# A fused attention and RWKV block on eight cores: maxima turned in two groups, w_qk on ScalarE's queue, new orders of the steps

### Which function is being tuned?

```python
h = layernorm(x)
q, k, v = split(h @ c_attn_w + c_attn_b)
scores = where(causal, q @ k.T / sqrt(16), lowest)          # per head
attn = softmax(scores)
# heads 0, 1, 2: attn times 1.6 on keys of the 1st, 2nd, last third, and normalised again
x = x + (attn @ v) @ c_proj_w + c_proj_b
y = layernorm(x)
y_prev = y shifted by one token, zeros first
xr, xk = mu_r * y + (1 - mu_r) * y_prev, mu_k * y + (1 - mu_k) * y_prev
out = x + sigmoid(xr @ W_r.T) * (square(relu(xk @ W_k.T)) @ W_v.T)
```

### Which lines change?

Three things change. The transposes of the negated maxima of tiles 2 and 3 are gathered in two steps of two groups of heads each, instead of four steps of one group, and VectorE's adds with them. The w_qk load is issued by ScalarE's queue behind `columns`, and the weight is stored so that each of the two issues has 128 rows of 2 KB instead of 256 of 1 KB. The four orders and the banks are new.

```diff
 PE_STEPS = """
-    warm0.0-7 hT0@0 warm1.0-1 hT1@1 warm2.0-1 qk0.3@2 qk0.1@3 qk0.2@4 hT2@5 qk0.0@6
-    max1.4@7|max1.6@0|max1.5@1|max1.7@2 max1.1@3|max1.0@5|max1.2@4|max1.3@6 qk1.1@2 qk1.0@7 qk1.3@5 qk1.2@0
-    max0.3@2|max0.0@4|max0.1@7|max0.2@6 turn1.0@5 turn1.1@3 v1@1 max2.13@0|max2.4@2|max2.7@3
...
-    max3.1@1|max3.10@7|max3.11@3 max2.6@2|max2.8@0 pv0.0@5 pv1.0@1 pv0.1 pv1.1 pv0.2 pv1.2 pv0.3 pv1.3 turn2.1@2
-    turn3.1@3 turn2.3@0 turn2.0@7 heads0.0@4 turn2.2@5 exp2.1@1|exp2.2@2|exp2.0@7 max3.15@6|max3.2@5|exp2.8@0
...
+    warm0.0-7 hT0@0 warm1.0-1 hT1@1 warm2.0-1 qk0.0@2 qk0.2@3 qk0.3@4 hT2@5 qk0.1@6
+    max1.1@7|max1.3@0|max1.2@1|max1.0@2 max0.2@3|max0.0@4|max0.1@5|max0.3@6 qk1.3@0 qk1.1@2 v1@6 qk1.0@0
+    max1.5@7|max1.4@1|max1.6@2|max1.7@4 max3.11@6|max3.12@5|max3.10@0 turn0.0@3 turn1.0@7 v0@1 qk1.2@0 turn1.1@2
...
+    max3.5@6|max3.2@3|max3.4@5 turn2.1@7 turn2.0@1 pv1.0@2 pv0.0@7 pv1.1 pv0.1 pv1.2 pv0.2 pv1.3 pv0.3
+    max3.7@0|exp2.8@3|exp2.6@1|exp2.1@5 max3.9@6|exp2.4@2|exp2.2@7|exp2.7@4 turn3.0@3 heads0.0@0 heads1.0@5
...
 DVE_STEPS = """
-    lnh0 lnh1 h0 h1 lnh2 rows0 h2 qk0.2-3 qk0.0-1 max1.7 max1.4 max1.0 max1.6 max1.2-3 max1.1 max1.5 max0.3 add1.1
...
-    max3.9 add2.1 add2.0 max3.12 add2.2-3 norm0 add3.1 max3.2 max3.15 max3.8 add3.0 norm1 add3.2 max3.13 lny0
-    max3.14 y0 add3.3 lny1 y1 mixr0 norm2 norm3 mixr1 mixk1 lny2 lny3 y2 y3 mixk2 mixr2 diff3 mixk3 out1.0 out0.0
-    out2.0 out3.1 out3.0"""
+    lnh0 lnh1 h0 h1 rows0 lnh2 h2 qk0.0-1 qk0.4-5 qk0.2-3 max1.3 max1.0 max0.3 max1.1-2 max0.0-2 max1.5 max1.4
...
+    add2.0 max3.4-5 max3.13 max3.7 max3.9 add3.0 norm0 norm1 max3.8 max3.15 add3.1 lny0 y0 lny1 y1 mixr0 norm2 norm3
+    diff1 mixk1 lny2 mixr1 y2 lny3 mixk2 y3 out0.0 diff3 mixk3 out1.0 out2.0 out3.1 out3.0"""
...
-    TURNS = [1, 2, 4, 4]
-    HEADS_FROM = [[0]] * (NT - 1) + [[0, NG - 1]]
+    TURNS = [1, 2, 2, 2]
+    HEADS_FROM = [[0], [0], [0], [0, 3]]
...
-            for i in reversed(range(NF)):
-                sp.dma_start(wqk_sb[:, i].rearrange("p n s q -> p n (s q)"), w_qk[i].rearrange("n p c -> p n c"))\
-                    .then_inc(wqk_loaded[i], 16)
             sp.dma_start(wv_sb[:], w_v).then_inc(wv_loaded, 16)
...
         def _(act):
             act.dma_start(columns_sb[:], columns).then_inc(columns_loaded, 16)
+            for i in reversed(range(NF)):
+                act.dma_start(wqk_sb[:, i].rearrange("p n s q -> p (n s q)"), w_qk[i]).then_inc(wqk_loaded[i], 16)
             act.wait_ge(zeroed, 1)
```

More of the change, by code:

```diff
@@ L11 @@
 PE_STEPS = """
-    warm0.0-7 hT0@0 warm1.0-1 hT1@1 warm2.0-1 qk0.3@2 qk0.1@3 qk0.2@4 hT2@5 qk0.0@6
-    max1.4@7|max1.6@0|max1.5@1|max1.7@2 max1.1@3|max1.0@5|max1.2@4|max1.3@6 qk1.1@2 qk1.0@7 qk1.3@5 qk1.2@0
-    max0.3@2|max0.0@4|max0.1@7|max0.2@6 turn1.0@5 turn1.1@3 v1@1 max2.13@0|max2.4@2|max2.7@3
-    max2.1@4|max3.3@5|exp1.0@1 v0@6 turn0.0@1 max3.0@7|exp1.3@3|exp1.6@4|exp1.1@5 max2.3@6|max3.5@0|exp1.2@2
-    max2.12@1|max2.14@4|exp0.3@5|exp0.1@7 max3.7@3|max2.5@0|exp0.2@2|exp1.4@6 max2.9@1|max3.4@5
@@ L17 @@
-    max3.6@4|exp0.0@0|exp1.7@6 max2.11@3|max2.2@2|max2.0@1|exp1.5@7 max2.15@5|max2.10@0|max3.9@4|max3.12@6
-    max3.1@1|max3.10@7|max3.11@3 max2.6@2|max2.8@0 pv0.0@5 pv1.0@1 pv0.1 pv1.1 pv0.2 pv1.2 pv0.3 pv1.3 turn2.1@2
-    turn3.1@3 turn2.3@0 turn2.0@7 heads0.0@4 turn2.2@5 exp2.1@1|exp2.2@2|exp2.0@7 max3.15@6|max3.2@5|exp2.8@0
-    max3.8@4|exp2.6@1|exp2.9@3 exp3.4@7|exp2.7@0|exp3.6@5 attnT0@6 turn3.0@1 heads1.0@4 exp3.2@2|exp2.11@3|exp3.1@1
-    max3.13@0|exp2.4@6|exp2.3@4 turn3.2@7 attnT1@1 proj0@3 max3.14@7|exp2.5@4|exp3.3@6|exp3.0@0
@@ L22 @@
[L22 to L25, removed]
-ACT_STEPS = """
[L27 to L31, removed]
@@ L32 @@
-DVE_STEPS = """
-    lnh0 lnh1 h0 h1 lnh2 rows0 h2 qk0.2-3 qk0.0-1 max1.7 max1.4 max1.0 max1.6 max1.2-3 max1.1 max1.5 max0.3 add1.1
-    max0.0 add1.0 max0.2 max0.1 max2.7 max2.1 max3.3 max2.13 max2.4 add0.0 max3.0 max3.5 max2.3 max2.12 max2.14
-    max2.5 max3.7 max2.9 max3.4 max3.6 max2.0 max2.11 max2.2 max2.10 max2.15 max3.1 max2.6 max3.11 max2.8 max3.10
-    max3.9 add2.1 add2.0 max3.12 add2.2-3 norm0 add3.1 max3.2 max3.15 max3.8 add3.0 norm1 add3.2 max3.13 lny0
-    max3.14 y0 add3.3 lny1 y1 mixr0 norm2 norm3 mixr1 mixk1 lny2 lny3 y2 y3 mixk2 mixr2 diff3 mixk3 out1.0 out0.0
-    out2.0 out3.1 out3.0"""
+    warm0.0-7 hT0@0 warm1.0-1 hT1@1 warm2.0-1 qk0.0@2 qk0.2@3 qk0.3@4 hT2@5 qk0.1@6
@@ new lines @@
+    max1.1@7|max1.3@0|max1.2@1|max1.0@2 max0.2@3|max0.0@4|max0.1@5|max0.3@6 qk1.3@0 qk1.1@2 v1@6 qk1.0@0
+    max1.5@7|max1.4@1|max1.6@2|max1.7@4 max3.11@6|max3.12@5|max3.10@0 turn0.0@3 turn1.0@7 v0@1 qk1.2@0 turn1.1@2
+    max3.14@7|max2.8@4|exp1.3@1|exp1.1@6 max2.9@5|max2.12@0 max3.1@3|exp0.0@1|exp0.2@4 max2.0@2|max2.14@6|exp0.1@0
+    max2.2@5|max2.7@1 exp1.5@7|exp1.2@6|exp0.3@0 max2.13@2|max2.11@4 max2.4@1|max2.10@3 max2.5@7|exp1.7@5|exp1.4@0
+    max2.1@4|max2.15@6|exp1.6@2 max2.6@3|max3.3@7|exp1.0@5 max2.3@1|max3.6@0|max3.13@4|max3.0@2
@@ new lines @@
+    max3.5@6|max3.2@3|max3.4@5 turn2.1@7 turn2.0@1 pv1.0@2 pv0.0@7 pv1.1 pv0.1 pv1.2 pv0.2 pv1.3 pv0.3
+    max3.7@0|exp2.8@3|exp2.6@1|exp2.1@5 max3.9@6|exp2.4@2|exp2.2@7|exp2.7@4 turn3.0@3 heads0.0@0 heads1.0@5
+    max3.8@1|exp3.1@6|exp2.10@4|exp2.3@3 attnT0@7 max3.15@0|exp2.0@2|exp3.2@5 exp3.6@4|exp3.0@1|exp3.7@7|exp3.5@3
+    turn3.1@6 attnT1@0 proj0@2 exp2.5@5|exp3.4@7|exp3.15@6|exp3.14@0 exp3.10@3|exp3.9@2|exp3.3@1 proj1@4 yT0@7
+    exp3.12@0|exp2.9@1|exp2.11@5 exp3.13@4|exp3.8@6|exp3.11@7 pv2.0@2 pv3.0@1 pv2.1 pv3.1 pv2.2 pv3.2 pv2.3 pv3.3@7
@@ new lines @@
+    heads2.0@5 heads3.0@0 heads3.1 yT1@3 attnT2@6 r0@4 proj2@2 k1@1 attnT3@7 k0@5 proj3@3 yT2@0 r1@6 w0@2 w1@1 yT3@7
+    k2@5 r2@4 k3@3 w2@0 r3@6 w3.1@7 w3@2"""
+ACT_STEPS = """
+    hT0 hT1 qk0.6-7 hT2 qk1.6-7 qk1.2-3 v1 qk1.0-1 v0 qk1.4-5 exp1.3 exp1.1 exp0.0-2 exp1.5 exp0.3 exp1.2 exp1.7
+    exp1.4 exp1.6 exp1.0 heads1.0 heads0.0 exp2.8 exp2.1 exp2.6-7 exp2.2 exp2.4 exp2.10 attnT0 exp2.3 exp3.1 exp2.0
+    exp3.2 exp3.7 attnT1 exp3.5 exp3.0 exp3.6 exp3.4 exp3.14 exp3.3 exp2.5 exp3.15 yT0 exp3.9 exp2.9 exp3.11 exp2.11
+    exp3.12 exp3.10 exp3.8 exp3.13 heads2.0 heads3.0-1 yT1 attnT2 relu1 attnT3 sq1 relu0 r0 sq0 yT2 r1 yT3 relu2 sq2
+    relu3 sq3 r2 r3"""
@@ new lines @@
+DVE_STEPS = """
+    lnh0 lnh1 h0 h1 rows0 lnh2 h2 qk0.0-1 qk0.4-5 qk0.2-3 max1.3 max1.0 max0.3 max1.1-2 max0.0-2 max1.5 max1.4
+    max3.10 max1.6 add1.0 max1.7 max3.11-12 add0.0 max2.8 add1.1 max2.12 max2.9 max3.14 max2.14 max2.0 max2.7 max3.1
+    max2.2 max2.11 max2.13 max2.10 max2.5 max2.4 max2.1 max2.15 max2.6 max3.3 max2.3 max3.0 add2.1 max3.6 max3.2
+    add2.0 max3.4-5 max3.13 max3.7 max3.9 add3.0 norm0 norm1 max3.8 max3.15 add3.1 lny0 y0 lny1 y1 mixr0 norm2 norm3
+    diff1 mixk1 lny2 mixr1 y2 lny3 mixk2 y3 out0.0 diff3 mixk3 out1.0 out2.0 out3.1 out3.0"""
@@ L39 @@
 POOL_STEPS = """
-    causal0 rsh0 rsh1 focus0 rsh2 mask1.1 v0 mask1.0 xb0 mask0.2 mask0.0 mask1.2 mask0.1 mask0.3 mask1.3 xb1 mask2.0
-    v1 rsy0 mask3.0 diff0 mask2.1-2 mask3.1-2 rsy1 mask2.3 mask3.3 mixk0 diff1 rsy2 rsy3 diff2 mixr3"""
+    causal0 rsh0 rsh1 focus0 rsh2 v0 mask0.1 mask0.0 mask0.3 mask1.2 mask1.1 mask1.0 mask0.2 mask1.3 xb0 v1 rsy0
+    mask3.1 mask2.0 mask3.0 diff0 mixk0 mask2.1 rsy1 mask2.2 mask3.2 mask2.3 mask3.3 xb1 rsy2 diff2 rsy3 mixr2 mixr3"""
 def steps(text):
@@ L811, in by_tile @@
     def by_tile(w):
-        return np.ascontiguousarray(w.reshape(D // P, P, 2, D // P, P).transpose(3, 0, 1, 2, 4).reshape(D // P, D // P, P, 2 * P))
+        return np.ascontiguousarray(w.reshape(D // P, P, 2, D // P, P).transpose(3, 1, 0, 2, 4).reshape(D // P, P, 2 * D))
     def by_half(b):
```

### Where does the old version spend its time?

One profiled execution on the slowest core, in us unless ns is written; L12 is line 12 of the kernel. 1 busy time (PEld: TensorE's weight loads), 2 busy tenths in 40 slices (PEclk: granted clock), 3 DMA queues, 4 the chain that ended last, 5 costly groups with the idle time before them and its releaser, 6 DMA issues.

```text
span 81.3 us, 2514 instructions; the slowest of 8 cores (79.3 to 81.3 us)
## 1 busy us (share of the span) xinstructions
PE 75.2 (92%) x980; PEld 64.4 (79%) x980; DVE 55.8 (69%) x212; ACT 40.0 (49%) x84; POOL 27.2 (33%) x59
## 2 busy tenths in 40 slices
PE   1969999999999999999999999999999999997940
PEld 1959888687878877976999897889999789885830
DVE  3867432799899887999978636960072869299570
ACT  3301156059222285940238899897936310725510
POOL 5547300000000008999500005736894303524000
PEclk9999999999999999999999999999999999999999
DMA  0659992000000000000000000000000000000232
GB/s 11 183 114 260 295 313 118 0 0 12 0 0 0 0 0 8 0 0 0 8 4 0 8 4 0 8 4 0 8 0 8 0 0 0 0 0 0 73 129 65
DMA packets 2700, 3.32 MB, mean 41 GB/s; under 512 B 384, under 2 KB 2304, under 8 KB 2688
## 3 DMA queue, kind: packets, MB, share of 16 engines
q1 hardware_dynamic: 2544, 3.15, 13.1%
q10 hardware_dynamic: 144, 0.01, 0.1%
HBM read 2.63 MB, written 0.52 MB: 39 GB/s over the span
## 4 chain that ended last, share of the span: by engine, by line
PE 80%; DVE 7%; DMA 4%; ACT 2%; issue 1%; POOL 1%; SPq 0%; DVEq 0%
PE psum L379 17%; PE psum L363 16%; PE psum L449 11%; PE psum L416 10%; PE psum L474 5%; DMA x_sb<-x 4%; PE psum L426 4%; PE psum L492 4%; DVE mixed_in L685 3%; PE psum L437 3%; PE psum L502 2%; PE psum L399 2%; PE psum L407 2%; PE psum L458 2%; PE psum L465 2%
## 5 line engine op out<-in xcount | busy, mean ns | idle before, releaser
L648 DVE CUSTOM_DVE_ANT_0 masked_scores<-psum,causal 128x512 bf16<-128x512 f32 (+3 forms) x64 | 27.2, 486 | 2.2 <-PE psum L363 2.0
L544 ACT ACTIVATE probs<-psum 128x512 f32<-128x512 f32 x40 | 21.3, 606 | 6.5 <-PE psum L379 6.2
L777 POOL TENSOR_SCALAR_AFFINE_SELECT probs<-probs 128x512 f32<-128x512 f32 x16 | 9.9, 639 | 33.2 <-ACT probs L544 33.2
L363 PE MATMUL psum<-qk 32*128 32x256 f32 (+3 forms) x128 | 19.0, 452 | 0.0
L379 PE MATMUL psum<-qk 32*128 32x128 f32 x320 | 18.2, 281 | 0.0
L379 PEld LDWEIGHTS psum<-qk 32*128 32x128 f32 x320 | 16.6, 186 | 1.4 <-DVE neg_max L648 0.6
L363 PEld LDWEIGHTS psum<-qk 32*128 32x128 f32 x128 | 9.4, 184 | 3.0 <-issue 1.2
L449 PE MATMUL psum<-probs,values 128*32 128x128 f32 x320 | 9.3, 274 | 0.0
L449 PEld LDWEIGHTS psum<-probs,values 128*32 128x32 f32 x320 | 8.5, 110 | 0.8 <-POOL probs L777 0.5
L416 PE MATMUL psum<-hT,wqk_sb 128*128 128x256 f32 x32 | 8.3, 413 | 0.0
L531 ACT ACTIVATE qk<-psum,columns_sb,own 128x256 f32<-128x256 f32 x12 | 5.8, 571 | 5.0 <-PE psum L416 5.0
(11 more groups left out here) (69 smaller groups left out, 89.6 us busy)
## 6 DMA issues: line engine op xcount, KB each, us to landing
wmix_sb<-w_mix SPq DMA_DIRECT2D x1, 768.0 KB, 8.4
wqk_sb<-w_qk SPq DMA_DIRECT2D x2, 256.0 KB, 6.5
out<-out_sb SPq DMA_DIRECT2D x3, 128.0 KB, 1.9
x_sb<-x SPq DMA_DIRECT2D x2, 128.0 KB, 3.1
x_sb<-x SPq DMA_DIRECT2D x1, 256.0 KB, 5.1
wv_sb<-w_v SPq DMA_DIRECT2D x1, 256.0 KB, 7.2
wproj_sb<-w_proj SPq DMA_DIRECT2D x1, 256.0 KB, 7.0
bv_sb<-b_v SPq DMA_DIRECT2D x1, 128.0 KB, 7.0
```

Of the source, the lines that this page charges most:

```text
L363: return pe.matmul(ps[:, n * w:(n + 1) * w], qk_by_group[row_group(j), 0, g, tile(t)], qk_by_group[row_group(j), 1, g, 0:w], start=True, s ...
L544: act.activation(probs[:, t % 2, first:first + S], bank_of(step, t, c)[:], ACT.Exp, scale=SCALE)\
L648: dve.tensor_tensor_reduce(masked_scores[:, done % 4, 0:w], bank_of(step, t, c)[:, e * w:(e + 1) * w], causal[:, S - w:S], -1.0, -NEVER, A ...
L777: pool.affine_select(out=diagonal, in_=diagonal, compare_op=ALU.is_ge, fill=0.0, base=0, pattern=[[0, GH], [1, P]], channel_multiplier=-1) ...
```

### How fast was the old version?

| | before |
|---|---|
| time, median of 3 runs (lowest to highest) | 82.33 us (81.91 to 82.71) |
| profiled execution: its own time | 83.04 us |
| profiled execution: span of the slowest core | 81.3 us |
| spans of the eight cores | 79.3 to 81.3 us |
| granted TensorE clock | 1.00 on six cores, 0.991 and 0.994 on two |
| busy: TensorE, VectorE, ScalarE, GpSimd | 75.2, 55.8, 40.0, 27.2 us |
| DMA packets | 2700, 3.32 MB |
| w_qk: two issues of 256 KB, time to landing | 6.5 us (median) |

### What was predicted before the run?

TensorE was taken to bound the kernel, busy 75.2 of 81.3 us. Head +0.2, fewer adds -0.4, new order -0.2 and tail 0 took 82.33 to 81.9 us, range 80.6 to 83.2.

### Faster or slower?

The kernel now needs 2.2% more time.

The changed kernel takes 84.16 us (median of 4, 83.69 to 84.44). Its ratio to the kernel before is 1.022, with a 95% interval of 1.013 to 1.031: slower by 1.3% to 3.1%. The prediction was 81.9 us with a range to 83.2.

A forecast was written before the change was run, and what follows sets the result against it.

The forecast's parts named there:

- w_qk would hold x back: Start of the kernel: w_qk, loading beside x, makes x's second tile land 0.25 to 0.7 us later.
- the head: Start, up to the first products with w_qk: later x, less what earlier weights give, sums to +0.2 us.
- The load of w_qk is hardly what is waited for: Start: first products wait for ScalarE's copy of hT, so issuing w_qk earlier gives at most 0.2 us.
- The middle: Between first products and last projection: fewer, wider VectorE adds give -0.4 us, the changed order of work -0.2 us.
- fewer adds: Eight VectorE adds become four wider ones, saving about 0.8 us of VectorE; perhaps half reaches TensorE: -0.4 us.
- the new order: Order hides the exponentials' wait for two groups' heads, puts v earlier, mixes last tiles differently: -0.2 us, uncertain.
- The tail: Behind the last projection: diff, mix and gate latencies keep their lengths, 0 us.
- The way to a slower kernel: x held back by a full 0.8 us plus a 0.4 us stall: 83.5 us; slower by over 1% had chance 0.23.
- a stall from the coarser turns: Gathering the maxima in fewer, larger steps adds a 0.4 us stall, counted only in the 83.5 us case.

### Why was the prediction wrong?

The main cause of the loss is the w_qk load, issued beside x instead of behind it. Done alone on the kernel before, it gave 84.15 us instead of 82.33 (ratio 1.017, 1.007 to 1.027). Taken back from the changed kernel, with the two parts loaded in the order of their use, it left a ratio to before of 0.994 (0.986 to 1.002), where the whole change had 1.022 (1.013 to 1.031). It costs in two ways: x lands later, and TensorE, left waiting, runs its first products at a slow rate on some cores. The second is the larger.

**That w_qk would hold x back was forecast; the size was not.** The prediction had the second tile of x land 0.25 to 0.7 us later and booked +0.2 us for the head. On average over eight cores the middle one of x's three landings came 4.1 us after issue instead of 2.7, so 1.4 us later and not 0.25 to 0.7, and the third load's 6.9 instead of 4.7; the first product with w_qk started 0.86 us later on average (7.95 to 8.81 us). The prediction counted only 64 to 128 KB of w_qk ahead of the second tile, at an unchanged rate of DMA. But the load ran beside all of x, and the rate fell too: from 2 to 3 us the eight cores moved 121 to 248 GB/s (mean 177), where before they moved 244 to 267 (mean 254). With w_qk back behind x it was 218 to 261 again. Why less is moved while both loads run is open. The Trainium skill, "DMA: Bandwidth & Descriptors", under "Queues, rings and completion order", states that each DMA engine goes round-robin between the queues for which it has work. By that rule x, which had the engines to itself ahead of w_qk, shares them from the moment ScalarE issues; the later landings agree. Rows of 2 KB are not to blame by themselves: behind x on SyncE's queue, with the part used first loaded first, they measured 0.997 (0.990 to 1.004) of before, and rows of 1 KB 0.994. Two things were not taken apart: whether rows of 1 KB beside x would delay it less, and whether it matters that SyncE issues w_v and what follows 1 us earlier once w_qk is off its queue.

**The step that failed outright is the one left out: TensorE's rate in the head.** The sum had no term for it. A late x leaves TensorE without work behind its warming products, the products of the identity that it starts with. On two cores it idled 1.7 to 1.9 us, and then the granted clock stood at 0.65 to 0.67 from 8 to 10 us and at 0.50, 1.2 GHz, from 10 to 12: the first twelve records with w_qk took 4.25 and 4.34 us instead of 2.86. On two more the record stayed at 1.00, but the rate had never risen from the slow one at which TensorE starts: up to the products with w_qk no product of the identity took less than 418 ns, where the other six cores had some of 275 ns. There the twelve took 3.43 and 3.68 us. These four were the longest of the eight cores, and the metric takes the longest. With four more products of the identity ahead of the first transposes, x no earlier and the first product even 0.24 us later, the kernel took 82.91 us (ratio 1.008, 1.003 to 1.013) in place of 84.16. So about 1.2 of the 1.8 us are the slow rate; the other 0.6 is the bare delay, less what the new orders gain. The granted clocks of all undisturbed executions say the same of its first form. A mean of 0.979 over a core's span, as on the two cores with the dip, stands for 3 of 32 cores of the changed kernel, for none of 48 with four more products, and for none of 160 of the kernel before. The Trainium skill, "TensorE: Matmul & The Clock Gate", Part 1, states that TensorE's clock is halved unless the engine has been busy recently, and warns that the recorded clock events have been observed to be unreliable. The trace agrees with both: a clock of 0.50 that follows the idle stretch, and slow products (1.06 us for four records that took 0.61 elsewhere) under a recorded 1.00.

**"The load of w_qk is hardly what is waited for" was read from one core.** It held on the slowest core of before, whose first product followed the copy of hT by 0.23 us. On six of the eight cores of before the chain went through w_qk's landing, which held the first product by 0.2 to 0.6 us. That opened a second loss: the new order begins with the part of w_qk that is loaded second, which the diff shows and the prediction passed over. With the load put back exactly as it was, the changed kernel did not recover but took 84.6 us (ratio 1.026, 1.012 to 1.040): the first product started at 9.39 us on average, waiting for its weights. Loading the other part first was worth 3.2% there (ratio 0.994, first product at 8.02 us). On ScalarE's queue the same swap gave 1.012 against 1.022, with intervals that overlap, so that a gain is not shown; with the swap, no core's first product waited for w_qk in the profiled execution, and it still started at 9.44 us on average, behind a late x.

**The middle came out as booked.** -0.6 us was booked for fewer adds (-0.4) and the new order (-0.2). From the first product with w_qk to the products of tile 2 with the values, a core needed 46.8 us before (54.70 - 7.92) and 46.1 us with the new orders and the load in its old place (53.69 - 7.62), both on core 5, at full rate: -0.7 us. VectorE's adds for tiles 2 and 3 were eight of 0.289 us and are four of 0.420, which saves 0.6 us, not the 0.8 that was estimated from 0.35 us, a mean over all widths. These are the rows of VectorE, by shape, of the kernel before and then of the changed one:

```profile
L656 DVE TENSOR_TENSOR qk<-psum,qk 128x128 f32<-128x128 f32 x8 | 2.2, 289 | 2.5 <-PE psum L437 2.5
L656 DVE TENSOR_TENSOR qk<-psum,qk 128x256 f32<-128x256 f32 x2 | 0.8, 420 | 0.0
```

```profile
L653 DVE TENSOR_TENSOR qk<-psum,qk 128x256 f32<-128x256 f32 x6 | 2.5, 420 | 1.0 <-PE psum L432 1.0
```

How much of the 0.7 us comes from the adds and how much from the order was not tried.

**The tail was booked as 0 and grew by 0.2 us**: from the products of tile 2 to the end of the span cores needed 25.0 to 25.3 us before and 25.4 after. Both together are -0.7 + 0.2 = -0.5 us, which agrees with the 0.994 measured with the load behind x; the interval of that ratio, 0.986 to 1.002, does not exclude that there is no gain.

**The way to a slower kernel was half right.** The prediction named a late x and a stall from the coarser turns, and gave 83.5 us for both. The late x came; the stall did not show (the middle got shorter), and the slow rate, which was not named, took its place.

### What carries over to other kernels?

A load issued on a second queue is not free: here it delayed what the first queue was loading by 1.4 to 2.2 us. Issue first what the chain waits for first, in the sequence in which the order of the work uses it, and when one of the two is changed, check the other. In a head that waits for DMA, look at the durations of TensorE's first records on every core, not only at the recorded clock: here a first product that came 0.9 us later was followed by a slow rate that cost another 1.2 us in the time of the slowest core, and four more products without use took those 1.2 us back.

### What was not expected of the hardware?

- The slow rate in the head has two forms: a rate that has risen and falls again (cores that idled 1.7 and 1.9 us, clock 0.50), and one that has not risen since the first product (421 ns for a record of 128x128, clock recorded as 1.00). The length of the gap alone does not decide between full and slow rate. In the changed kernel a core that idled 0.62 us before its first transposes ran at the slow rate and one that idled 1.07 us at full rate; with 12 warming products one that idled 1.59 us ran at full rate. What decides it was not settled.
- The records can say 1.00 while products take 1.7 times as long (four records in 1.06 us instead of 0.61).
- With rows of 2 KB on SyncE's queue the two parts of w_qk had nearly the same time from issue to landing (5.0 and 5.5 us on core 0); with 1 KB rows 5.2 and 6.5 us. The time did not gain from it.
